# One tuned four-layer kernel: a second load buffer, an earlier weight chunk, a one-pass spread and a split last tile

**Profile.** The page is one execution under the profiler, slowest core; times in us unless marked ns, Lnnn a source line. Parts: engine busy times, 40 slices in busy tenths (PEclk is TensorE's granted clock), DMA queues, the critical chain, the costliest instruction groups (busy, mean ns, idle before and its releaser), DMA issues.

```text
span 425.1 us, 8861 instructions
## 1 busy us (share of the span) xinstructions
PE 417.7 (98%) x3554; PEld 316.9 (75%) x3554; DVE 268.9 (63%) x590; ACT 123.9 (29%) x298; POOL 65.9 (16%) x59
## 2 busy tenths in 40 slices
PE   8999999999999999999999999999989999999996
PEld 5687667868768788888888888776756567777885
DVE  4895382256219225767775677585778987897871
ACT  1573230111122015224233252220423333355130
POOL 2000320330150033100100101000000143044130
PEclk9999999999999999999999999999999999999999
DMA  8994423032001000001102016059330000002222
GB/s 271 287 385 121 79 85 111 0 90 60 0 0 49 2 0 26 2 24 52 52 26 100 1 51 174 0 174 291 99 101 2 2 0 3 0 22 81 102 99 99
DMA packets 31875, 33.18 MB, mean 78 GB/s; under 512 B 5830, under 2 KB 22726, under 8 KB 31304
## 3 DMA queue, kind: packets, MB, share of 16 engines
q1 hardware_dynamic: 31568, 32.51, 24.7%
q10 hardware_dynamic: 144, 0.16, 0.1%
q0 software_dynamic: 128, 0.00, 0.0%
HBM read 23.76 MB, written 8.91 MB: 77 GB/s over the span
## 4 chain that ended last, share of the span: by engine, by line
PE 92%; DMA 3%; ACT 1%; DVE 1%; issue 1%; SPq 1%; ACTq 0%; DVEq 0%
PE bank L1198 24%; PE bank L1200 23%; PE bank L1199 23%; PE bank L1209 6%; PE bank L1448 3%; PE bank L1590 2%; PE bank L1468 2%; DMA stage<-in_b 1%; DMA xf<-scratch_x 1%; PE bank L1293 1%; PE bank L1535 1%; PE bank L1609 1%; PE bank L1477 1%; PE bank L1616 1%; PE bank L1536 1%; PE bank L1478 1%
## 5 line engine op out<-in xcount | busy, mean ns | idle before, releaser
L1198 PE MATMUL bank<-wa_hi,y_hi 128*128 128x512 f32 x192 | 78.0, 406 | 1.2 <-DVE y_lo L717 0.9
L1200 PE MATMUL bank<-wa_hi,y_lo 128*128 128x512 f32 x192 | 75.0, 391 | 0.0
L1199 PE MATMUL bank<-wa_lo,y_hi 128*128 128x512 f32 x192 | 75.0, 390 | 0.0
L1198 PEld LDWEIGHTS bank<-wa_hi,y_hi 128*128 128x128 f32 x192 | 36.0, 188 | 16.1 <-issue 7.9
L1200 PEld LDWEIGHTS bank<-wa_hi,y_lo 128*128 128x128 f32 x192 | 36.0, 188 | 7.9
L1199 PEld LDWEIGHTS bank<-wa_lo,y_hi 128*128 128x128 f32 x192 | 36.1, 188 | 6.9 <-issue 0.2
L634 POOL TENSOR_TENSOR st_lo<-F,st_hi 128x512 fp32r<-128x512 f32 x16 | 20.5, 1289 | 120.0 <-ACT st_hi L416 82.1
L731 DVE TENSOR_TENSOR x<-bank,x 128x512 f32<-128x512 f32 (+1 forms) x48 | 31.6, 679 | 8.9 <-PE bank L1200 8.8
L747 DVE TENSOR_TENSOR F<-bank,coef 128x512 f32<-128x512 f32 x16 | 11.0, 691 | 37.7 <-PE bank L1200 37.6
L705 DVE TENSOR_TENSOR F<-bank,ctx_b 128x512 f32<-128x512 f32 x28 | 17.4, 683 | 25.8 <-PE bank L1209 25.8
L536 ACT ACTIVATE F<-bank,bias_t 128x128 f32<-128x128 f32 x80 | 21.5, 393 | 37.3 <-PE bank L1448 35.2
(11 more groups left out here) (200 smaller groups left out, 742.8 us busy)
## 6 DMA issues: line engine op xcount, KB each, us to landing
xf<-in_x SPq DMA_DIRECT2D x16, 256.0 KB, 4.9
x<-in_x SPq DMA_DIRECT2D x4, 1024.0 KB, 18.5
scratch_x<-x SPq DMA_DIRECT2D x16, 256.0 KB, 2.1
xf<-scratch_x SPq DMA_DIRECT2D x16, 256.0 KB, 4.0
out_x<-x SPq DMA_DIRECT2D x16, 256.0 KB, 2.1
x<-in_worg SPq DMA_DIRECT2D x1, 1024.0 KB, 7.2
raw_dn<-in_lora_dn SPq DMA_DIRECT2D x1, 1024.0 KB, 13.0
raw_up<-in_lora_up SPq DMA_DIRECT2D x1, 1024.0 KB, 15.0
```

The source lines that it names most:

```text
L1198: mm(out, lh, rh, start=first, stop=False, skip_group_check=True)
L1199: mm(out, lh, rl, start=False, stop=False, skip_group_check=True)
L1200: return mm(out, ll, rh, start=False, stop=last, skip_group_check=True)
```

**Timings so far.**

| | before |
|---|---|
| median of 3 runs | 426.32 us |
| profiled execution, its own time | 426.91 us |
| its span | 425.1 us |
| TensorE (PE) busy | 417.7 us, 98% |
| VectorE (DVE) busy | 268.9 us, 63% |
| ScalarE (ACT) busy | 123.9 us, 29% |
| GpSimd (POOL) busy | 65.9 us, 16% |
| granted TensorE clock | full in all 40 slices |
| chain that ended last: PE, DMA, ACT, DVE | 92%, 3%, 1%, 1% |

**Reference program.**

```python
x = x + ffn0(conv0(x, cond))      # grouped 9-tap conv; x @ W_org + 8 softmax-weighted LoRA experts
x = x + ffn1(mix1(x, cond))       # per-batch 32x32 mix of 8 kernels (softmax attention); top-16 of 64 experts
x = x + ffn2(conv2(x, cond))      # grouped 9-tap conv; the feed-forward step below
x = x + ffn3(mix3(x, cond))       # per-batch mix; x @ W + bias + low-rank update

def ffn2(x):
    H = einsum('btd,od->bto', x, W) + b
    z = einsum('btd,dr->btr', x, A)                       # r = 32
    H_slice, delta_slice = H[:, anchors, :8], einsum('bar,er->bae', z[:, anchors], LiMEs)
    logits = 0.5 * H_slice / max(abs(H_slice)) + 0.5 * delta_slice / max(abs(delta_slice))
    probs = softmax(logits)
    weights = probs * sigmoid((probs - second_largest) / 0.5)
    weights = repeat(weights / sum(weights), 2, axis=1)
    p_mix = einsum('bte,er->btr', weights, LiMEs)          # the "spread"
    return H + einsum('btr,ro->bto', z * p_mix, Bmat) * 0.5
```

**Modification.**

- `xf2`, a second buffer of the form of `xf`, lies in the room of layer 1's weights; it takes layer 2's last group, so that its convolution stands ahead of `apply_w2(1, 2)` on TensorE. VectorE's order around it changes: `conv2_y(3)` before `add_to_x(2, 1, 2)`, and `add_to_x(2, 1, 3)` behind the low parts of group 3.
- `stage1_in(0)` is issued ahead of the mixed kernels' store; the conversion of layer 2's convolution weights, which frees its buffer, is earlier on VectorE.
- The spread takes rounded parts stacked over 24 rows (weights high, low, high against LiMEs high, high, low): one fp32r matmul for each group. VectorE makes the parts of the weights in two operations. The first group's order of `scale_z`, `w3_sum(3)`, `zp_lo`, the additions and the phases of `apply_w2(2, 3)` changes too.
- The last tile is made as two halves of 256 columns in banks 7 and 3; each half is added and stored by itself.

```diff
-        w2T = over_wb("w2T", [E2, NG, G * P], 8 * KB)
+        w2T = over_wb("w2T", [3 * E2, NG, G * P], 8 * KB, F32R)
+        xf2 = over_wb("xf2", [P, G, TB, M + 2], 8 * KB)
+        lw = over_up("lw", [P, NT, 3 * E2], 0, F32R)
+        limes_hi = sb("limes_hi", [E2, ZS], F32R)
+        limes_lo = sb("limes_lo", [E2, ZS])
+        limes_f = sb("limes_f", [3 * E2, ZS])
+        limes_r = sb("limes_r", [3 * E2, ZS], F32R)
...
+        def tail_bank(h):
+            return (7, 3)[h]
...
             next_xhat(0)
+            stage1_in(0, first=True)
             sp.wait_ge(s["agg_sb"], 4)
...
             sp.dma_start(agg[:, :, :], agg_dram[0]).then_inc(s["agg_in"], 16)
-            stage1_in(0, first=True)
+            sp.wait_ge(s["limes_lo"], 1)
+            for k, part in enumerate((limes_hi[:, :].bitcast(F32), limes_hi[:, :].bitcast(F32), limes_lo[:, :])):
+                sp.dma_start(limes_f[k * E2:(k + 1) * E2, :], part).then_inc(s["limes_in"], 16)
...
             sp.wait_ge(s["y_ps"], 2 * NT)
             sp.dma_start(agg[:, :, :], agg_dram[1]).then_inc(s["agg_in"], 16)
             sp.wait_ge(s["spill_done"], 16 * NT)
-            with sp.Fori(1, NG - 1) as i:
-                sp.wait_ge(s["y_ps"], upto(2, i, G - 1))
-                for t in range(G):
-                    sp.dma_start(xf[:, t, :, 1:M + 1], refill[bass.ds(i * G + (G + t), 1)].rearrange("a p b m -> (a p) b m"))\
-                        .then_inc(s["xf_in"], 16)
+            for t in range(G):
+                sp.dma_start(xf2[:, t, :, 1:M + 1], refill[NT - G + t]).then_inc(s["xf2_in"], 16)
+            sp.wait_ge(s["y_ps"], upto(2, 1, G - 1))
+            for t in range(G):
+                sp.dma_start(xf[:, t, :, 1:M + 1], refill[2 * G + t]).then_inc(s["xf_in"], 16)
             out_tok = out.rearrange("(n b) i r m -> n (b i) (r m)", b=TB)
-            with sp.Fori(0, NG) as i:
+            with sp.Fori(0, NG - 1) as i:
                 for t in range(G):
                     sp.wait_ge(s["x_new"], upto(3, i, t))
                     sp.dma_start(out_tok[bass.ds(i * G + t, 1)].rearrange("a p n -> (a p) n"), x_tile(i, t)).then_inc(s["out_done"], 16)
-            sp.wait_ge(s["out_done"], 16 * NT)
+            for t in range(G - 1):
+                sp.wait_ge(s["x_new"], upto(3, NG - 1, t))
+                sp.dma_start(out_tok[NT - G + t], x[:, NT - G + t, :]).then_inc(s["out_done"], 16)
+            for h in range(2):
+                sp.wait_ge(s["tail_new"], h + 1)
+                sp.dma_start(out_tok[NT - 1][:, h * D // 2:(h + 1) * D // 2], x[:, NT - 1, h * D // 2:(h + 1) * D // 2]).then_inc(s["out_done"], 16)
+            sp.wait_ge(s["out_done"], 16 * (NT + 1))
         @block.scalar
...
-                copy(w2T[:, i], pb[mix_bank(i)][0:E2, :], ACT.Copy).then_inc(s["wT_sb"], 1)
+                copy(w2T[:, i], pb[mix_bank(i)][0:3 * E2, :], ACT.Copy).then_inc(s["wT_sb"], 1)
...
             w3_hi(1)
             mix_w_sb(0)
             w3_hi(2)
+            zp_hi(0)
             w3_hi(3)
-            zp_hi(0)
             mix_y(3, 0)
             mix_w_sb(1)
             mix_y_hi(3, 0)
...
+            dve.wait_ge(s["conv2_in"], 16)
+            conv_w_by_group(1)
+            tt(e3w[:, :], cst[:, C_E3:C_E3 + 2], cst[:, C_E3 + 2:C_E3 + 4], ALU.mult).then_inc(s["e3_ready"], 1)
+            limes = cst[0:E2, C_LIMES:C_LIMES + ZS]
+            nc.vector.tensor_copy(limes_hi[:, :], limes).then_inc(s["limes_hi"], 1)
+            dve.wait_ge(s["limes_hi"], 1)
+            tt(limes_lo[:, :], limes, limes_hi[:, :].bitcast(F32), ALU.subtract).then_inc(s["limes_lo"], 1)
...
-            dve.wait_ge(s["conv2_in"], 16)
-            conv_w_by_group(1)
-            tt(e3w[:, :], cst[:, C_E3:C_E3 + 2], cst[:, C_E3 + 2:C_E3 + 4], ALU.mult).then_inc(s["e3_ready"], 1)
...
+            nc.vector.memset(xf2[:, :, :, 0:M + 2:M + 1], 0.0).then_inc(s["border2_set"], 1)
...
             add_to_x(2, 0, 2)
             add_to_x(2, 0, 3)
+            dve.wait_ge(s["limes_in"], 48)
+            nc.vector.tensor_copy(limes_r[:, :], limes_f[:, :]).then_inc(s["limes_ready"], 1)
             slices(1)
             slice_max(1)
             anchors(1)
...
             add_to_x(2, 1, 1)
             for r in range(1, R):
                 conv_y_lo(2, 2, r)
+            conv2_y(3)
             add_to_x(2, 1, 2)
-            conv2_y(3)
             conv2_turn(3)
-            add_to_x(2, 1, 3)
             slices(2)
             slice_max(2)
...
             anchors(2)
             for r in range(1, R):
                 conv_y_lo(2, 3, r)
+            add_to_x(2, 1, 3)
             add_to_x(2, 2, 0)
             dve.wait_ge(s["b3_in"], 80)
             dve.wait_ge(s["e3_ready"], 1)
...
             then(nc.vector.reduce_sum(lgs[:, 1], lg[:, 7], AX.X))
             then(ts(lgs[:, 2], lgs[:, 1], 1e-9, None, ALU.add))
             then(nc.vector.reciprocal(lgs[:, 3], lgs[:, 2]))
-            tt(lg[:, 0], lg[:, 7], per_tile(lgs[:, 3]), ALU.mult).then_inc(s["w_ready"], 1)
+            tt(lg[:, 0], lg[:, 7], per_tile(lgs[:, 3]), ALU.mult).then_inc(s["w_f"], 1)
+            dve.wait_ge(s["w_f"], 1)
+            nc.vector.tensor_copy(lw.rearrange("p n (k e) -> p n k e", k=3)[:, :, 0:3:2],
+                                  lg[:, 0].unsqueeze(2).broadcast_to((P, NT, 2, E2))).then_inc(s["w_hi"], 1)
+            dve.wait_ge(s["w_hi"], 1)
+            tt(lw[:, :, E2:2 * E2], lg[:, 0], lw[:, :, 0:E2].bitcast(F32), ALU.subtract).then_inc(s["w_ready"], 1)
             def scale_z(i):
...
             w3_sum(2)
             dve.wait_ge(s["bm_hi"], 1)
             split_b()
+            scale_z(0)
             w3_sum(3)
-            scale_z(0)
+            zp_lo(0)
             add_to_x(2, 2, 1)
-            zp_lo(0)
             add_to_x(2, 2, 2)
             add_to_x(2, 2, 3)
             for t in range(G):
...
                         add_delta(i + 1, t)
                 for t in range(1, G):
                     add_to_x(3, i - 1, t)
-            for t in range(G):
+            for t in range(G - 1):
                 add_to_x(3, NG - 1, t)
+            for h in range(2):
+                dve.wait_ge(s["tail_ps"], h + 1)
+                dve.wait_ge(s["bias3_added"], NT)
+                part = slice(h * D // 2, (h + 1) * D // 2)
+                tt(x[:, NT - 1, part], pb[tail_bank(h)][:, part], x[:, NT - 1, part], ALU.add).then_inc(s["tail_new"], 1)
         @block.tensor
...
                 mm(out, lh, rl, start=False, stop=False, skip_group_check=True)
                 return mm(out, ll, rh, start=False, stop=last, skip_group_check=True)
-            def conv(layer, i):
+            def conv(layer, i, xt=xf):
                 w = conv_w[layer // 2]
                 for d in range(3):
...
                         rows = slice(32 * j, 32 * j + 32)
                         for q in range(M // 32):
                             last = mm(pb[j][32 * q:32 * q + 32, :].rearrange("p (t b m) -> p t b m", t=G, b=TB), w[rows, d, :],
-                                      xf[rows, :, :, d + 32 * q:d + 32 * q + 32], start=(d == 0), stop=(d == 2),
+                                      xt[rows, :, :, d + 32 * q:d + 32 * q + 32], start=(d == 0), stop=(d == 2),
                                       tile_position=(32 * j, 32 * q), skip_group_check=True)
                         if d == 2:
                             last.then_inc(s["y_ps"], 1)
...
             apply_w2(1, 0, phases=range(3, 4))
             conv2(2)
             apply_w2(1, 1)
+            pe.wait_ge(s["y_f"], upto(1, 2, CG - 1))
+            pe.wait_ge(s["xf2_in"], 16 * G)
+            pe.wait_ge(s["border2_set"], 1)
+            conv(2, 3, xf2)
             apply_w2(1, 2)
-            pe.wait_ge(s["y_turned"], upto(1, 2, CG - 1))
-            pe.wait_ge(s["xf_in"], xf_bytes(2, 3))
-            conv(2, 3)
             apply_w2(1, 3)
             pe.wait_ge(s["y_f"], upto(1, 3, CG - 1))
...
             merge_w3(1)
             merge_w3(2)
             apply_w2(2, 2)
-            apply_w2(2, 3, phases=range(2))
+            apply_w2(2, 3, phases=range(3))
             def turn_w(i):
                 for t in range(G):
-                    last = nc.tensor.transpose(pb[mix_bank(i)][0:E2, t * P:(t + 1) * P], lg[:, 0, G * i + t], ident)
+                    last = nc.tensor.transpose(pb[mix_bank(i)][0:3 * E2, t * P:(t + 1) * P], lw[:, G * i + t].bitcast(F32), ident)
                 last.then_inc(s["wT_ps"], 1)
             def mix_limes(i):
                 pe.wait_ge(s["wT_sb"], i + 1)
-                mm(pb[limes_bank(i)][0:ZS, :], cst[0:E2, C_LIMES:C_LIMES + ZS], w2T[:, i, :], start=True, stop=True).then_inc(s["pm_ps"], 1)
+                mm(pb[limes_bank(i)][0:ZS, :], limes_r[:, :], w2T[:, i, :], start=True, stop=True).then_inc(s["pm_ps"], 1)
             def deltas(i):
...
                     mm(pb[t][:, :], ZP[:, t * P:(t + 1) * P], BM[:, :], start=True, stop=True).then_inc(s["delta_ps"], 1)
```

(24 more changed lines are left out.)

**Estimate beforehand.** TensorE, busy 98% of the span at full clock, was taken to bound the kernel. Gains of 1.4 + 0.8 + 1.9 + 0.1 = 4.2 us gave 422.1 us, range 420.3 to 424.2.

**After the run.** The kernel now needs 0.97% less time.

The changed kernel takes 422.44 us (median of four runs, 421.83 to 423.08), against 426.11 us for the kernel before, timed beside it: 3.7 us less by the medians. The ratio estimated from the runs is 0.9903 with a 95% interval of 0.9879 to 0.9926, which is 4.1 us less. The forecast was 422.1 us.

The account below looks back on a forecast made before the run.

Parts of the forecast that it names:

- The weight chunk: Layer 0's second group: loading layer 1's chunk early removes TensorE's wait, three phases taking 2.06 us instead of 3.5; gain 1.4 us.
- Layer 2's last group: The refill's 1.18 us wait goes, about 0.4 comes back from an addition ahead of the maximum; net gain 0.8 us.
- Layer 3's spread: Four spreads get shorter: the first gains nothing, the second about half, third and fourth in full; net gain 1.9 us.
- four spreads of 1.02 us become one pass of 0.23: Layer 3: each spread takes 0.23 us, as the passes of the delta product show, saving 0.79 us each.
- The last tile: End of the run: halved eviction and last store save 0.5 us, 24 half-width passes take 0.4 back; net 0.1 us.
- The strongest way to slower: Half-width passes cannot hide loads (2.5 us more), VectorE eats layers 2 and 3's gains, first wait moves: 428.0 us; slower 0.03.

**Why the sum came out right although three of its terms did not.**

**The outcome and its main cause.** The kernel went from 426.11 to 422.44 us because TensorE, busy 98% of the span, lost two waits (for low parts of layer 0's second group, and for the refill of layer 2's one load buffer) and 2.4 us of spread passes (four times 0.61, of which 1.4 us reached the end), and because the last eviction and store became shorter. In the two traces the weight chunk's early load gave 1.6 us, the one-pass spread 1.4, the second load buffer 1.1 and the split last tile 0.5: 4.7 us. Putting the chunk's load back behind the store alone cost 1.30 us at that place (423.72 us in time), the fp32 spread back alone 1.40 (423.61 us), the single buffer back alone 0.98 (422.87 us), the whole last tile back alone 0.53 in the trace and nothing that the time shows (422.55 us). These sum to 4.2 us, against 4.1 by the timed ratio of 0.9903 (3.2 to 5.2) and 3.7 by the medians. The traced pair shows more because its execution before, 426.91 us, was slower than all four timed ones.

**The weight chunk (forecast 1.4 us, measured 1.6 in the traces and 1.3 when put back alone).** The forecast was that the first chunk of layer 1's weights lands late, that ScalarE rounds it ahead of layer 0's second group, and that TensorE's phases wait for it. It was right in size, and right that the rounding of the late chunk delayed these phases. The mechanism had a second half that the forecast did not see. With the chunk still loaded late but rounded behind the high parts of y, the stretch from layer 0's first to its second scores took 33.74 us, as with the early load (33.73). With the chunk late and rounded ahead it took 35.03, and 34.34 when GpSimd's low parts of the chunk were held until VectorE had finished its own. So 0.6 us was the queue of ScalarE, and 0.7 us GpSimd, whose work then fell beside VectorE's low parts and stretched one from 0.69 to 0.86 us and a pair from 1.28 to 1.79. The Trainium skill, "SBUF — State Buffer", section "Who interferes with whom", says that a VectorE instruction with two SBUF inputs contends with a GpSimd instruction that reads SBUF. The trace agrees: VectorE's additions that read one operand from a bank took 0.68 us beside the same GpSimd work, as they did without it.

**Layer 2's last group (forecast 0.8 us, measured 1.1 in the traces and 1.0 when put back alone).** The forecast was that a second load buffer removes a wait of 1.18 us, and that an addition put ahead of layer 2's maximum gives back 0.4. The wait went, as forecast. The step that was off is the 0.4: only 0.1 us came back against the kernel before, as the stretch from layer 0's second scores to layer 3's weight products fell by 1.10 us.

**Layer 3's spread (forecast 1.9 us, measured 1.4).** The failed step is the price of one pass, "four spreads of 1.02 us become one pass of 0.23". (Its terms, half of 0.79 and twice 0.79, make 2.0 and not 1.9.) The 0.23 was the spacing of products that follow each other. A spread, alone between products of other shapes, takes 0.40 to 0.41 in the chain, so it lost 0.61 us and not 0.79. The timeline suggests why, but no run tests it: the weight load of a spread, 0.15 us, starts together with its product (both at 370.20 us), while in a row of products each load starts with the product before it (59.21 us), and so is hidden. The Trainium skill says in "FP8 and Floating Point Precision", section "TensorE Precision Notes", that a true fp32 product is four passes. The trace does not count the passes, as it records two products for each fp32 spread; by four, the 0.61 us would be three passes of 0.20 each, an estimate, near the 0.23 of passes in a row. The first spread gained nothing, as forecast: from layer 3's weight products to its first mixing it took 19.38 us before, 19.33 after and 19.35 with the fp32 product put back, since VectorE's additions (1.89 and 2.40 us in the chain) now end last ahead of it, and TensorE waits 0.4 us for them. The second gained 0.18, not half of 0.79: the delta product behind it, which waits for VectorE's chain, stretched from 0.93 to 1.17 us, and the rest of the loss is not traced to one place. The third and fourth gained 0.60 and 0.61.

**The last tile (forecast 0.1 us, measured 0.5).** The forecast was 0.5 us saved by a last eviction and store of half the size, and 0.4 lost because 24 half-width passes replace 12. The 0.4 is mis-sized: 24 passes at 0.12 us cost TensorE 0.17 more than 12 at 0.23. The weight loads, 0.19 us by their records, stayed hidden. The saving was 0.70 and not 0.5: 0.27 at the eviction and 0.43 behind it.

**The strongest way to slower did not come.** It needed half-width passes of 0.22 us, a longer VectorE chain that eats the gains of layers 2 and 3, and a first wait that only moves. (With 2.5 us lost and 0.5 saved at the end its terms make 428.3 us, not 428.0.) The passes took 0.12, the two layers gained 1.1 and 1.4 us, and TensorE's waits on the low parts of layer 0's second group are gone from its list.

Four terms of 1.4, 0.8, 1.9 and 0.1 stood for 1.3, 1.0, 1.4 and 0.5 when each part was put back alone. The total was met by luck: a spread that was 0.5 too large and a chunk 0.1 too large offset a buffer 0.2 too small and a tail 0.4 too small.

**What to carry to other kernels.**

A load that an engine waits for in its own order delays what is queued behind it, needed or not. Before moving the load, ask whether the waiting instruction can stand later: here that gave the same 1.3 us. Price a product that stands alone by a row of one that stands alone, not by the spacing of a row of them. And when a product gets shorter, look at what VectorE still has to do ahead of the next wait: here one saving in four vanished there, and most of a second.

**What the runs showed of the hardware that was not expected.**

Half of a loss of 1.30 us, at a place where the profile named VectorE's low parts as what TensorE waited for, was GpSimd working at the same moment: the same subtraction took 0.86 us beside it and 0.69 alone, GpSimd's own two took 3.01 us beside it and 2.55 alone, and holding GpSimd back returned 0.69 us to TensorE. Weight loads of 128 columns, with records of 0.19 us, hid behind passes that started every 0.12 us.
